# The load into the fourth buffer of the second expert matrix moves behind the slot rows of the first two expert steps

### What does this kernel compute?

```python
D = softmax(logits, axis=1)                  # over tokens
C = softmax(logits.reshape(b, m, n * p), -1) # over the 1024 slots
Xs = einsum('bmd,bmnp->bnpd', x, D)          # slots: 64 experts x 16 rows per image
hdn = layernorm(Xs) ; hdn = gelu(hdn @ w1[n] + b1[n])     # 192 -> 384, per expert
Ys = hdn @ w2[n] + b2[n]                                  # 384 -> 192
Y = einsum('bsd,bms->bmd', Ys, C)            # back to tokens, added to h
```

### What does the change do?

`w_2[3]` is left out of the loads that go ahead of the last image's slot stores. It is issued right behind the loads of `x[0]` and `x[1]`, so ahead of the quarters 1 to 3 and of `x[2]`, `x[3]`. Nothing else is changed.

```diff
@@ def load_late_weights():
             attention.all_attended(sp)
-            for k in range(EARLY_W2, W2_BUFS):
+            for k in range(EARLY_W2, W2_BUFS - 1):
                 weights.load_w_2(sp, k)
             for k in range(EARLY_W1, W1_BUFS):
                 weights.load_w_1(sp, k)
@@ def load_first_x(steps):
             for k in steps:
                 weights.load_x(sp, slots_dram, k, weights.x[k], weights.x_in[k])
+            if steps[0] == 0: weights.load_w_2(sp, W2_BUFS - 1)
```

### What did one profiled run look like?

How to read it: one execution, slowest core, us unless ns; L and a number is a source line. 1 busy time by engine, 2 the same in 40 slices (tenths; PEclk the granted TensorE clock), 3 DMA queues, 4 the chain that set the end, 5 groups by cost and what they waited for, 6 DMA issues and landing times.

```text
span 761.2 us, 13595 instructions; the slowest of 8 cores (754.8 to 761.2 us)
## 1 busy us (share of the span) xinstructions
PE 688.4 (90%) x5160; PEld 603.6 (79%) x5160; DVE 454.0 (60%) x1416; ACT 312.0 (41%) x854; POOL 172.7 (23%) x174
## 2 busy tenths in 40 slices
PE   4579999999988989999999999997769999999995
PEld 3358888888877867888878888776769999999995
DVE  5347666765676355888888888867632323433326
ACT  1133333334322433666667566575424333132211
POOL 2352564355412000111111111011200111001112
PEclk9778999999989867999999999999769999999999
DMA  9200000000000064010101010010878999997222
GB/s 203 61 1 11 13 0 11 12 1 1 1 1 1 2 187 135 1 43 2 43 1 44 1 43 15 28 43 1 238 199 242 271 287 306 297 295 211 63 63 64
DMA packets 44858, 65.50 MB, mean 86 GB/s; under 512 B 2641, under 2 KB 35191, under 8 KB 44504
## 3 DMA queue, kind: packets, MB, share of 16 engines
q1 hardware_dynamic: 35210, 58.19, 26.6%
q10 hardware_dynamic: 9584, 6.45, 4.1%
HBM read 50.84 MB, written 7.50 MB: 77 GB/s over the span
## 4 chain that ended last, share of the span: by engine, by line
PE 63%; DVE 20%; POOL 6%; ACT 4%; issue 3%; DMA 3%; SPq 0%; POOLq 0%; DVEq 0%; ACTq 0%
PE psum L2280 8%; PE psum L2249 6%; PE psum L2289 5%; PE psum L1553 5%; PE psum L1409 4%; PE psum L1599 4%; PE psum L440 3%; PE psum L2255 3%; PE psum L527 3%; PE psum L541 3%; PE psum L1479 2%; PE psum L1466 2%; ACT ad_weights L1699 2%; POOL tm_zrstd L332 2%; POOL tm_grstd L332 2%
## 5 line engine op out<-in xcount | busy, mean ns | idle before, releaser
L2358 ACT ACTIVATE exp_hid<-psum,expw_vectors 128x128 f32<-128x128 f32 x192 | 51.4, 399 | 108.1 <-PE psum L2255 108.1
L1699 ACT ACTIVATE ad_weights<-psum,ad_npk 98x98 f32<-98x98 f32 x192 | 56.2, 397 | 30.2 <-DVE ad_npk L1845 30.2
L1355 POOL TENSOR_TENSOR ad_s_rstd<-ad_s_veps,ad_mhalf 128x2 f32<-128x2 f32 x32 | 22.6, 706 | 177.3 <-DVE ad_s_veps L1939 177.3
L2213 POOL TENSOR_TENSOR exp_y_tile<-exp_y_tile,exp_b 128x768 f32<-128x768 f32 x14 | 23.2, 1677 | 156.6 <-DMA exp_y_tile<-exp_y 156.6
L527 PE MATMUL psum<-tm_m_xnT,tm_moe 97*96 97x196 f32 (+1 forms) x256 | 55.8, 372 | 0.0
L2398 DVE COPY exp_y<-psum 128x384 f32<-128x384 f32 x32 | 17.8, 557 | 60.6 <-PE psum L2280 60.6
L1553 PE MATMUL psum<-ad_d_xnT,ad_phi 96*128 96x196 f32 x256 | 51.0, 345 | 0.6 <-ACT ad_d_xnT L1726 0.6
L1599 PE MATMUL psum<-ad_d_xn,ad_d_weights 98*128 98x193 f32 x256 | 49.9, 338 | 1.6 <-ACT ad_slot_in L1746 1.6
L527 PEld LDWEIGHTS psum<-tm_m_xnT,tm_moe 97*96 97x96 f32 (+1 forms) x256 | 46.5, 188 | 3.0 <-issue 0.3
L541 PE MATMUL psum<-tm_moe,tm_hidT 97*98 97x192 f32 (+1 forms) x256 | 47.3, 326 | 1.0 <-DVE tm_logits L882 1.0
L332 POOL TENSOR_TENSOR tm_zrstd<-tm_zvar,tm_mhalf 98x24 f32<-98x24 f32 x8 | 33.3, 4162 | 62.9 <-DVE tm_zvar L777 62.9
(11 more groups left out here) (247 smaller groups left out, 1505.9 us busy)
## 6 DMA issues: line engine op xcount, KB each, us to landing
expw_w<-in_soft_w SPq DMA_DIRECT2D x20, 1152.0 KB, 16.3
exp_w<-in_soft_w SPq DMA_DIRECT2D x12, 1152.0 KB, 15.7
expw_x<-slots SPq DMA_DIRECT2D x16, 384.0 KB, 13.5
exp_y_tile<-exp_y ACTq DMA_DIRECT2D x64, 96.0 KB, 7.6
slots<-ad_slot_in SPq DMA_DIRECT2D x7, 768.0 KB, 3.3
tm_xp<-in_patches SPq DMA_DIRECT2D x8, 196.0 KB, 2.4
out<-exp_acc SPq DMA_DIRECT2D x8, 147.0 KB
tm_moe<-in_moe SPq DMA_DIRECT2D x1, 1155.0 KB
```

The lines of the kernel that those rows point to most:

```text
L1699: ins = nc.scalar.activation(weights[:, j, columns], ps[0:TP, j, columns], ACT.Exp, bias=npk[:, h, t:t + 1])
L2358: ins = nc.scalar.activation(hid[k % 2][:, m, e], ps[0:128, HIDS[e], m * ROWS:(m + 1) * ROWS], ACT.Gelu, bias=b_1[:, k * GE + e, m:m + 1])
```

### How long did it take before?

| | |
|---|---|
| Time, median of 3 runs | 764.67 us (763.58 to 765.3) |
| Profiled execution: its time, and the span of its slowest core (core 5) | 763.4 us, 761.2 us |
| Spans of cores 0 to 7 | 754.8, 758.8, 759.5, 757.2, 758.1, 761.2, 757.9, 759.5 us |
| Mean granted clock of TensorE, core 5 | 0.939 |
| TensorE busy, share of the span | 90% |
| TensorE's wait for `x[0]`, cores 0, 2, 5, 7 | 2.4, 5.1, 6.5, 5.2 us |
| Slot store of a whole image, median from issue to landing | 3.3 us |
| The four quarter stores, from issue to landing | 5.7 to 7.8 us |

### What was predicted before the run?

TensorE idles 6.52 us for the first slot rows, behind a chain of transfers with a store queued behind weight loads. 764.7 - 4.1 = 760.6 us, taken as 760.9 since cores do not gain alike; range 759.4 to 764.2.

### Did it help?

Run time stayed within half a per cent, down by 0.31%.

| | before | after |
|---|---|---|
| Time, median of 20 runs | 765.37 us | 762.94 us |
| Ratio, 95% interval | | 0.9969 (0.996 to 0.9978) |
| Span of the slowest core, profiled execution | 761.2 us (core 5) | 759.4 us (core 0) |
| Mean span of the eight cores | 758.4 us | 755.6 us |
| TensorE's wait for `x[0]`, mean of the cores, slowest core | 4.4, 6.5 us | 1.65, 3.8 us |

The ratio stands for 2.4 us: faster, with an interval that leaves out 1. The lines of the kernel after stand one lower than before (`L2104` is `L2105` now).

The account below looks back on a forecast made before the run.

Parts of the forecast that it names:

- The store waits behind weights, and 1.18 MB at 287 GB/s are worth 4.1 us: First quarter store, 7.9 us on its way, about 4.6 us of it queueing; taking `w_2[3]` out ahead saves 4.1 us.
- The read of `x[0]` keeps its 4.6 us, from request to TensorE's start: Start of expert stage: `x[0]`, asked for near 547.7, reaches TensorE 4.6 us later as before, near 552.2.
- the way to the other side: Behind the request for `x[0]`: weight load and quarters share its engines, stretching the read by 4 us; time 765.5 us.
- All cores gain nearly the same: Wait for `x[0]`: other slow cores wait 5.1 and 5.2 us, so can gain nearly the same 4.1 us.
- The load's new place costs nothing later: Expert stage: `w_2[3]` is first used some 50 us later; step 2's rows land near 560, before their need.

### Why was the prediction right, with a gain 1.4 us too high?

**The main cause of the outcome.** TensorE stands idle at the start of the expert stage until the first slot rows, `x[0]`, have been read back from DRAM, and SyncE may ask for them only when a small slot store has landed that queues behind late weight loads. Taking 1.18 MB of weights, `w_2[3]`, from ahead of that store shortened it, from its issue to the request for `x[0]`, from 6.5 to 2.8 us in the mean of the cores (7.9 to 3.5 us from slowest core to slowest core). The idle time fell from 4.4 to 1.65 us in the mean and from 6.5 to 3.8 us on the slowest core, and the kernel by 2.4 us (ratio 0.9969, 0.996 to 0.9978). With all three late weights moved behind the first four reads the store took 1.9 to 2.0 us on every core, the idle time 0.16 us in the mean, and the ratio was 0.9907.

**How far off the size was.** The prediction took 3.8 us off (764.7 to 760.9), 4.1 for the shorter queue less 0.3 because the cores do not gain alike; 20 runs of each kernel gave 2.4 us. A second measurement of the same two kernels, with four runs of the changed one, gave a ratio of 0.9950 (0.9933 to 0.9967), 3.8 us. So how much was missing is less certain than where: in both profiled executions the mean read of `x[0]` was longer than before by 0.9 us.

**The store waits behind weights, and 1.18 MB at 287 GB/s are worth 4.1 us: right.** The store gained 3.6 us in the mean and 4.4 us from slowest core to slowest core. The HBM Reference of the Trainium skill, Specifications (TRN2), says that the two cores of a domain share its bandwidth and gives each about 358 GB/s when both stream; this case's window just ahead of the store shows 287 GB/s at full DMA share, and the measured rate is the one that sized this term.

**The read of `x[0]` keeps its 4.6 us, from request to TensorE's start: the step that failed, by its size.** The read took 6.27 us on the slowest core instead of 4.58, and 4.66 instead of 3.79 in the mean. The wait on the slowest core is the sum of the terms: 6.52 - 4.41 + 1.69 = 3.80, measured 3.79. That the read may be stretched had been named as the way to the other side, but as a full 4 us; it took 1.7. Copying `w_2[3]` from another buffer in SBUF, in the same place of the queue, brought every read to 4.24 us or less; issuing the real load behind the first six reads, to 4.72 us or less. So it is the load's reading from HBM, close behind the request, that goes with the long reads; the same bytes on the core's own engines did not bring them. Each of these two is one profiled execution of eight cores. In both profiled executions of the changed kernel the long read sat on the core of each neighbouring pair that asked later in its own span. On the slowest core its DMA engines moved next to nothing for 3.7 us behind the request, and then went at the usual pace. DMA: Bandwidth & Descriptors of the Trainium skill, Latency and other measured facts, gives HBM's access latency as 0.2 us on average and 2 us at high load. The first 200 GB/s came 1.7 to 2.5 us later on that core than on two cores with shorter reads, which is of that size; no run here measures the latency by itself.

**What stays open.** With all three weight loads directly behind `x[0]` and `x[1]`, and none ahead of the store, the longest read was 4.72 us. With `w_2[3]` alone behind the first four reads two cores still read for 5.24 and 4.99 us, though their own `w_2[3]` was issued after `x[0]` had landed. A weight load behind the rows is therefore neither enough for a long read nor always part of it; something of the two loads still ahead of the store, or of how far apart the two cores of a pair are, may belong to it. A spread up to about 4.8 us is there without any of this: with all three late weights behind the first four reads, and so issued after `x[0]` had landed by each core's own clock, the longest read was 4.81 us. Which core's load of `w_2[3]` does the harm, the own or the neighbour's, wasn't tried apart either.

**All cores gain nearly the same: half right.** Three of eight cores had no wait left (they had 3.6 to 6.5 us before), while three others kept 3.4 to 3.9 us. The metric is the slowest core, and it was one of these. Which cores they are changes: core 0 waited 2.4 us before and 3.8 after, and not at all in the second execution of the changed kernel.

**The load's new place costs nothing later: right, with less room than it looked.** No wait for `x[2]` or for `w_2[3]` appeared. With all three weight loads in that place TensorE waited 4.4 to 8.8 us for `x[2]`, the way from step 0 to step 2 grew from 11.5 to 17.4 us in the mean, and the kernel was slower than before (ratio 1.0038, 1.0021 to 1.0054).

### What carries over to other kernels?

On a queue that is served in order, a small store that gates a read belongs ahead of every bulk load that is needed later; the gain is about the bytes taken out over the measured rate (4.1 us by that sum, 3.6 in the mean of the cores), and at most the wait that each core has. Put the bulk load behind all reads that are needed next, not behind the first of them: the place behind the first was paid by the read beside it (1.7 us here), and with three loads there by the one behind it (6 us). For one load the times alone do not settle this, as the ratio with it behind the first four reads, 0.9932, has an interval that meets that of the changed kernel's second measurement; for three they do (0.9907 against 1.0038). And do not take over the duration of a read from before when the change puts other HBM reads close to it.

### What did the runs show of the hardware?

- A read's start can be late by about 2 us while the core's own DMA engines are idle: 4.5 us instead of 2 to 2.8 us from request to 200 GB/s. Bytes queued on the core's own engines look different: while the loads ahead of the store drained, the engines were at full share, at 287 GB/s.
- A merged row of DMA issues can be mostly waiting. The three quarter stores with all late weights behind `x[3]` stand as 5.90 us on core 2, but the kernel makes SyncE wait before each for the slot rows of that quarter. Asked for one by one they took 0.50, 0.33 and 0.32 us:

```profile
547.70 0.50 SPq L1343 DMA_DIRECT2D slots<-ad_slot_in  x1
550.01 0.33 SPq L1343 DMA_DIRECT2D slots<-ad_slot_in  x1
553.27 0.32 SPq L1343 DMA_DIRECT2D slots<-ad_slot_in  x1
```

  A single issue did take long where much was queued: with all three late weights directly behind `x[1]`, the first quarter store behind them took 3.98 us on core 0:

```profile
551.18 3.98 SPq L1343 DMA_DIRECT2D slots<-ad_slot_in  x1
```

- TensorE's granted clock was 0.50 in the 4.55 us of idling before its first expert work (a granted level of 1.2 GHz), and 0.63 over the 13.7 us that follow. The window rows of core 5 of before for both stretches, with columns as in the other windows: start and end, length, busy time of PE, PEld, DVE, ACT and POOL, clock, DMA share, GB/s:

```profile
551.75:556.30 4.55, 0.00 (x0) 0.00 (x0) 0.00 (x0) 0.64 (x2) 0.00 (x0) 0.50 0.60 142
556.30:570.00 13.70, 11.84 (x76) 10.98 (x76) 6.10 (x19) 3.47 (x5) 0.00 (x0) 0.63 0.78 227
```

  The shorter wait did not bring this back: from `x[0]` to `x[2]` TensorE took 11.5 us before and 11.9 and 11.3 us in the two executions of the changed kernel. Nor does a core without a wait always have the clock. With all late weights behind `x[3]`, cores 1 and 0 did not wait for `x[0]`, and from its transposing to that of `x[2]` the one took 9.40 us at a mean granted clock of 0.84, the other 12.24 us at 0.59 (means over stretches at 1.2 and at 2.4 GHz). At this place the clock is worth up to 2.8 us a core, as much as the change gained; why it came back sooner on one core stays open:

```profile
551.21:560.61 9.40, 7.98 (x70) 7.36 (x69) 7.11 (x27) 2.94 (x4) 0.97 (x2) 0.84 0.59 175
546.69:558.93 12.24, 10.82 (x69) 10.13 (x68) 7.19 (x27) 2.93 (x4) 0.97 (x2) 0.59 0.78 270
```
